# Attention logits from W times the attention vectors, and the maxima beside the projection

**Trace summary.** How to read it: one execution, slowest core, us unless ns; L and a number is a source line. 1 busy time by engine, 2 the same in 40 slices (tenths; PEclk the granted TensorE clock), 3 DMA queues, 4 the chain that set the end, 5 groups by cost and what they waited for, 6 DMA issues and landing times.

```text
span 3879.6 us, 43855 instructions
## 1 busy us (share of the span) xinstructions
PE 3192.3 (82%) x12823; PEld 1784.9 (46%) x12823; DVE 2325.0 (60%) x5535; ACT 1113.2 (29%) x2605; POOL 914.6 (24%) x1300
## 2 busy tenths in 40 slices
PE   5658699967999689998299999956498937997998
PEld 2224266632666434665244444423366415654444
DVE  5889899967999769997400000044765266733333
ACT  0558144420444303443011111122365005630000
POOL 4730466612666125663200000020000000000000
PEclk9989899988999889999599999978799968996999
DMA  3010444512544224443388888732101011000001
GB/s 80 3 36 2 127 132 132 132 41 79 141 132 133 65 60 130 133 132 93 117 319 314 304 320 299 284 134 105 55 1 51 0 49 55 1 30 25 22 32 37
DMA packets 143958, 420.64 MB, mean 108 GB/s; under 512 B 17825, under 2 KB 22664, under 8 KB 142985
## 3 DMA queue, kind: packets, MB, share of 16 engines
q1 hardware_dynamic: 93385, 262.69, 18.7%
q0 software_dynamic: 50224, 152.22, 15.0%
q10 hardware_dynamic: 144, 3.28, 0.2%
HBM read 387.91 MB, written 30.09 MB: 108 GB/s over the span
## 4 chain that ended last, share of the span: by engine, by line
PE 42%; DVE 10%; issue 5%; ACT 3%; DMA 1%; POOL 1%; DVEq 0%; POOLq 0%; SPq 0%; ACTq 0%; PEldq 0%
PE PS L1175 10%; PE PS L1254 6%; PE PS L1191 5%; PE PS L1036 4%; PE PS L1291 4%; PE PS L1298 4%; PE PS L1002 3%; DVE RO L1856 3%; ACT RB L951 2%; PE PS L1264 2%; DVE RB L1881 2%; DVE RO L1843 1%; DVE RO L1875 1%; PE PS L1003 1%; PE PS L1149 1%
## 5 line engine op out<-in xcount | busy, mean ns | idle before, releaser
L718 POOL DMA_INDIRECT XRT<-xl_d,idxr x423 | 413.5, 978 | 181.7 <-issue 115.5
L1002 PE MATMUL PS<-XRT,RO 128*128 x1584 | 436.2, 385 | 20.1 <-DVE RW L1471 8.5
L1254 PE MATMUL PS<-RA,RB 128*128 128x257 f32 x1600 | 401.6, 397 | 59.4 <-DVE RB L1881 56.7
L1036 PE MATMUL PS<-XRT,RW 128*128 128x257 f32 x1692 | 411.6, 384 | 22.1 <-DVE RA L1508 19.4
L1254 PEld LDWEIGHTS PS<-RA,RB 128*128 128x128 f32 x1600 | 289.1, 192 | 171.6 <-DVE RB L1881 101.3
L1036 PEld LDWEIGHTS PS<-XRT,RW 128*128 128x128 f32 x1692 | 314.4, 190 | 88.6 <-issue 17.8
L1474 DVE SCALAR_TENSOR_TENSOR RW<-RW,RB 128x512 f32<-128x512 f32 x528 | 342.8, 686 | 0.0
L1471 DVE TENSOR_TENSOR RW<-PS,XRT 128x512 f32<-128x512 f32 x423 | 281.4, 687 | 13.9 <-PE PS L1003 2.6
L1800 DVE TENSOR_TENSOR RA<-XRT,PS 128x512 f32<-128x512 f32 x54 | 37.1, 688 | 414.9 <-ACT XRT L888 414.9
L1508 DVE SCALAR_TENSOR_TENSOR RA<-RA,first,PS 128x514 f32 x264 | 197.6, 749 | 63.2 <-PE PS L1036 62.7
L1002 PEld LDWEIGHTS PS<-XRT,RO 128*128 128x128 bf16 x1584 | 144.5, 98 | 183.5 <-issue 23.6
(11 more groups left out here) (335 smaller groups left out, 4865.5 us busy)
## 6 DMA issues: line engine op xcount, KB each, us to landing
XRT<-in_L_ffn_w_down SPq DMA_DIRECT2D x27, 2048.0 KB, 12.0
RW<-in_L_ffn_w_gate SPq DMA_DIRECT2D x14, 2048.0 KB, 8.5
RW<-in_L_ffn_w_up SPq DMA_DIRECT2D x14, 2048.0 KB, 13.2
RA<-in_L_ffn_w_gate SPq DMA_DIRECT2D x13, 2048.0 KB, 8.6
RA<-in_L_ffn_w_up SPq DMA_DIRECT2D x13, 2048.0 KB, 13.2
XRT<-m_d SPq DMA_DIRECT2D x16, 640.0 KB, 8.9
RW<-in_L_ffn_W SPq DMA_DIRECT2D x16, 512.0 KB, 4.7
xl_d<-RA SPq DMA_DIRECT2D x6, 1290.0 KB, 6.2
```

The lines of the kernel that those rows point to most:

```text
L718: pool.indirect_dma_start(ring[u % (2 * SLOTS)], None, table, bass.IndirectOffsetOnAxis(ap=index, axis=0)).then_inc(s_g[c % SLOTS], 16)
L1002: mmul(b, onehots(i, t, 1), xr3f[:, bass.ds(n * (3 * D) + part * D, D)], start=(part == 0), stop=False)
L1036: last = mmul(bank(5 + half, HS), wring[:, t % 4, :], ring[t % (2 * SLOTS)][:, HS * half:HS * half + HS], start=(j == 0), stop=(j == 1))
L1254: last = mmul(bank(4 * (g % 2) + j, C + 1), wts[c % 3][:, j * P:j * P + P], hx4[:, s, h, :], start=(s == 0), stop=(s == NT - 1))
```

**Timings so far.**

| quantity | value |
|---|---|
| median of 3 runs | 3882.82 us (3879.98 to 3883.26) |
| the profiled execution | 3881.4 us, span 3879.6 us |
| busy: TensorE matmul, VectorE, ScalarE, GpSimd | 3192.3, 2325.0, 1113.2, 914.6 us |
| first projection, first to last tile | about 2597 to 2677 us of the span |
| first aggregation starts, ends | 2764, 2983 us |
| second projection starts | 2997.5 us |
| second aggregation starts | 3215.5 us |
| granted TensorE clock, 3180 to 3210 us | 0.50 |
| granted TensorE clock, 3210 to 3240 us | 0.83 |
| granted TensorE clock, 3240 to 3270 us | 1.00 |

**Task.**

```python
def gat_conv(x, src, dst, W, a_src, a_dst, bias):     # x:[n,d_in], W:[d_in,H*C]
    h = (x @ W).reshape(n, H, C)
    al_s = jnp.einsum('nhc,hc->nh', h, a_src)
    al_d = jnp.einsum('nhc,hc->nh', h, a_dst)
    e = leaky_relu(al_s[src] + al_d[dst], 0.2)
    emax = segment_max(e, dst, n)
    w = jnp.exp(e - emax[dst])
    denom = segment_sum(w, dst, n)
    alpha = w / denom[dst]
    out = segment_sum(h[src] * alpha[:, :, None], dst, n)
    return out.reshape(n, H * C) + bias
...
h = relu(gat_conv(x, src, dst, W1, a_src1, a_dst1, b1))      # d_in = 512
h = relu(gat_conv(h, src, dst, W2, a_src2, a_dst2, b2))      # d_in = 1024
return h @ Wfc + bfc
```

**Modification.** The logits of all rows are now made from x and the products W a, since (x W) a = x (W a). `attend` on VectorE multiplies each of the 4 or 8 blocks of W by the 8 vectors (32 products of 256 elements in the first layer, 64 in the second) into WA, 8 columns a block. TensorE multiplies WA by all transposed rows ahead of the projection (4 or 8 matmuls for each of three column chunks), ScalarE copies the three results to `alrows`, and the source logits go out and come back as rows from there. Ten small transposes behind tile 0 make the columns. VectorE's loop over tiles keeps only the masks (first layer), and the maxima follow without waiting for the projection, except that in the first layer they follow the last mask. The transpose of the maxima's results stands behind tile 9 in the first layer and tile 7 in the second (`MAXIMA_AT`). For the first layer the vectors are loaded earlier, into another place, and `attend` stands ahead of the sums of the gathered expert outputs; for the second layer the vectors are loaded at the same point as before, the end of the first aggregation, and TensorE waits for `attend` before it starts on the layer.

```diff
--- before.py
+++ after.py
@@ -22,6 +22,7 @@
 TILES = 2 * NSUP
 COLS = TILES + NT
 BYPE = 48
+MAXIMA_AT = (NT - 1, 7)
 BYACT = 4
 FIELDS = 9
 UN = 8
@@ -275,14 +276,18 @@
         countT = XRT[:, 0:NT * HALF].bitcast(I16).rearrange("p (s n) -> p s n", n=NP)
         ROx = RO[:, :].bitcast(F32)
         outs = ROx[:, 0:NT * HC].rearrange("p (n c) -> p n c", c=HC)
-        masked = [RO[:, 2 * o:2 * o + NP] for o in (6400, 7168)]
+        masked = [RO[:, 2 * 6400:2 * 6400 + NP], RB[:, 1280:1920].bitcast(BF16)]
         rowst = ROx[:, 7040:7168]
         wide = [ROx[:, 7168 + NP * u:7168 + NP * u + NP] for u in range(2)]
-        junk8 = RO[:, 2 * 9728:2 * 9728 + 8 * C].rearrange("p (j c) -> p j c", c=C)
+        junk8 = ROx[:, 10240:11264].rearrange("p (j c) -> p j c", c=C)
+        early = (ROx[:, 7168:7168 + HC], ROx[:, 7168 + HC:7168 + 2 * HC])
+        alrows = RB[0:2 * H, 0:NP]
+        WA = first[:, :, :].rearrange("p a s -> p (a s)")[:, 0:64].rearrange("p (c j) -> p c j", j=2 * H)
         gb = XRT[:, 6400:6400 + HC]
         bfc = XRT[:, 6400:6400 + D]
         srow = [RT[:, 2560 + NP * h:2560 + NP * h + NP] for h in range(H)]
         drow = [RT[:, 2560 + NP * (H + h):2560 + NP * (H + h) + NP] for h in range(H)]
+        seen = [drow, [ROx[:, 7168:8448], ROx[:, 8448:9728], ROx[:, 9728:11008], RB[:, 0:NP]]]
         arg = [ROx[:, 10240:10752], ROx[:, 10752:11264], RB[:, 1536:2048]]
         wts = [RB[:, 512 * u:512 * u + 512] for u in range(3)]
         al2 = sb("al2", [P, 4, H, NT])
@@ -454,6 +459,9 @@
         s_cbd = sem("s_cbd")
         s_dve = sem("s_dve")
         s_out = sem("s_out")
+        s_wa, wa0 = s_pa, BYPE
+        s_alc, alc0 = s_btd, HALVES
+        s_alk, alk0 = s_pc, 1
 
 
 
@@ -570,46 +578,48 @@
             reload(T0 - 1, (T0 - 1) % 2, False, False)
             store(T0 - 1, (T0 - 1) % 2)
 
-            def vectors(k):
+            def vectors(k, asv, adv):
                 sp.dma_start(asv, a[f"L1_gnn_a_src{k + 1}"].rearrange("h c -> (h c)").partition_broadcast(P)).then_inc(s_ga, 16)
                 sp.dma_start(adv, a[f"L1_gnn_a_dst{k + 1}"].rearrange("h c -> (h c)").partition_broadcast(P)).then_inc(s_ga, 16)
                 sp.dma_start(gb, a[f"L1_gnn_b{k + 1}"].partition_broadcast(P)).then_inc(s_ga, 16)
 
             sp.wait_ge(s_y, T0)
             sp.dma_start(W1, a["L1_gnn_W1"].rearrange("(c p) d -> p c d", p=P)).then_inc(s_gw, 16)
+            vectors(0, *early)
             sp.wait_ge(s_h, NT * 5)
-            vectors(0)
             sp.dma_start(x_d, XRT[:, 0:NT * D]).then_inc(s_xd, 16)
             for k in range(2):
                 if k:
 
                     sp.wait_ge(s_ag, CHUNKS1)
                     sp.wait_ge(s_gev, H * NT)
-                    vectors(1)
+                    vectors(1, asv, adv)
                     sp.wait_ge(s_tp, 7 * NT)
                     sp.dma_start(RO[:, 0:NT * NP], mask_d).then_inc(s_maskd, 16)
-                else:
+
+                sp.wait_ge(s_als, k + 1)
+                flat = al_d[k].rearrange("(a n) p -> a (n p)", n=NT)
+                sp.dma_start(flat, alrows[0:H, :]).then_inc(s_ald, 16)
+                sp.wait_ge(s_ald, 16 * (k + 1))
+                for h in range(H):
+                    if h == H - 1:
+                        sp.wait_ge(s_alc, alc0 + k + 1)
+                    sp.dma_start(seen[k][h], flat[h].partition_broadcast(P)).then_inc(s_srow[h], 16)
+                if k == 0:
                     sp.wait_ge(s_mask, NT)
                     sp.dma_start(mask_d, RO[:, 0:NT * NP]).then_inc(s_maskd, 16)
-
-                sp.wait_ge(s_als, k + 1)
-                sp.dma_start(al_d[k], rowst[0:H * NT, :]).then_inc(s_ald, 16)
-                sp.wait_ge(s_ald, 16 * (k + 1))
+                sp.wait_ge(s_ms, k + 1)
+                sp.dma_start(m_d[k], rowst[0:2 * H * NT, :]).then_inc(s_md_d, 16)
+                sp.wait_ge(s_md_d, 16 * (k + 1))
                 sp.wait_ge(s_proj, NT * (4 + k))
-                flat = al_d[k].rearrange("(a n) p -> a (n p)", n=NT)
+                below = m_d[k].rearrange("(a n) p -> a (n p)", n=NT)
                 for h in range(H):
-                    sp.dma_start(srow[h], flat[h].partition_broadcast(P)).then_inc(s_srow[h], 16)
+                    sp.dma_start(drow[h], below[h].partition_broadcast(P)).then_inc(s_drow[h], 16)
+                    sp.dma_start(srow[h], below[H + h].partition_broadcast(P)).then_inc(s_drow[h], 16)
                 if k == 0:
                     sp.dma_start(W2, a["L1_gnn_W2"].rearrange("(c p) d -> p c d", p=P)).then_inc(s_gw, 16)
                 else:
                     sp.dma_start(Wfc, a["L1_gnn_Wfc"].rearrange("(c p) d -> p c d", p=P)).then_inc(s_gw, 16)
-                sp.wait_ge(s_ms, k + 1)
-                sp.dma_start(m_d[k], rowst[0:2 * H * NT, :]).then_inc(s_md_d, 16)
-                sp.wait_ge(s_md_d, 16 * (k + 1))
-                below = m_d[k].rearrange("(a n) p -> a (n p)", n=NT)
-                for h in range(H):
-                    sp.dma_start(drow[h], below[h].partition_broadcast(P)).then_inc(s_drow[h], 16)
-                    sp.dma_start(srow[h], below[H + h].partition_broadcast(P)).then_inc(s_drow[h], 16)
             sp.wait_ge(s_ag, 2 * CHUNKS1)
             sp.dma_start(XRT[:, 0:NT * D], x_d).then_inc(s_xd, 16)
             sp.wait_ge(s_gev, 2 * H * NT)
@@ -921,6 +931,10 @@
             for k in range(2):
                 if k == 0:
                     widen(0)
+                act.wait_ge(s_alt, k + 1)
+                for q, (t0, w) in enumerate(CHUNKS):
+                    last = act.copy(alrows[:, t0:t0 + w], bank(4 + q, w)[0:2 * H, :])
+                last.then_inc(s_als, 1)
                 for n in range(NT):
                     if k == 0 and n + 1 < NT:
                         widen(n + 1)
@@ -933,10 +947,9 @@
                             act.wait_ge(s_ct, 3 * n + u + 1)
                             act.copy(countT[:, b0:b0 + nb, n * P:n * P + P],
                                      bank(4 + (3 * n + u) % 4, nb * P).rearrange("p (b t) -> p b t", b=nb)).then_inc(s_ctk, 1)
-                act.wait_ge(s_alt, k + 1)
-                act.copy(rowst[0:H * NT, :], bank(7, P)[0:H * NT, :]).then_inc(s_als, 1)
-                act.wait_ge(s_mt, k + 1)
-                act.copy(rowst[0:2 * H * NT, :], bank(7, P)[0:2 * H * NT, :]).then_inc(s_ms, 1)
+                    if n == MAXIMA_AT[k]:
+                        act.wait_ge(s_mt, k + 1)
+                        act.copy(rowst[0:2 * H * NT, :], bank(7, P)[0:2 * H * NT, :]).then_inc(s_ms, 1)
 
                 for c in range(CHUNKS1):
                     h, q, n = c // 30, c // 10 % 3, c % 10
@@ -1217,6 +1230,11 @@
             for k in range(2):
                 pe.wait_ge(s_gw, 16 * (k + 1))
                 pe.wait_ge(s_tpc, 5 * NT + 2 * NT * k)
+                pe.wait_ge(s_wa, wa0 + k + 1)
+                for q, (t0, w) in enumerate(CHUNKS):
+                    for c in range((4, 8)[k]):
+                        last = mmul(bank(4 + q, w)[0:2 * H, :], WA[:, c, :], xTg[:, c, t0:t0 + w], start=(c == 0), stop=(c == (4, 8)[k] - 1))
+                last.then_inc(s_alt, 1)
                 for n in range(NT):
                     if n >= 2:
                         pe.wait_ge(s_h2, NT * k + n - 1)
@@ -1226,7 +1244,14 @@
                             last = mmul(bank(2 * (n % 2) + side), xTg[:, c, n * P:n * P + P], w[:, c, 512 * side:512 * side + 512],
                                         start=(c == 0), stop=(c == kc - 1))
                     last.then_inc(s_proj, 1)
+                    if n == 0:
+                        pe.wait_ge(s_als, k + 1)
+                        for m in range(NT):
+                            last = nc.tensor.transpose(bank(7)[:, 2 * H * m:2 * H * m + 2 * H], alrows[:, m * P:m * P + P], ident[0:2 * H, 0:2 * H])
+                        last.then_inc(s_alc, 1)
                     if k == 0:
+                        if n == 1:
+                            pe.wait_ge(s_alk, alk0 + 1)
                         pe.wait_ge(s_cf, n + 1)
                         for u, (b0, nb) in enumerate(BLOCKS):
                             if 3 * n + u >= 4:
@@ -1235,13 +1260,12 @@
                                 last = nc.tensor.transpose(bank(4 + (3 * n + u) % 4)[:, j * P:j * P + P],
                                                            wide[n % 2][:, (b0 + j) * P:(b0 + j) * P + P], ident)
                             last.then_inc(s_ct, 1)
+                    if n == MAXIMA_AT[k]:
+                        if k == 0:
+                            pe.wait_ge(s_ctk, 3 * NT)
+                        pe.wait_ge(s_mn, k + 1)
+                        nc.tensor.transpose(bank(7, P)[0:2 * H * NT, :], al2[:, 1:3, :, :].rearrange("p a h n -> p (a h n)"), ident).then_inc(s_mt, 1)
                 pe.wait_ge(s_h2, NT * (k + 1))
-                pe.wait_ge(s_ctk, 3 * NT)
-                pe.wait_ge(s_rows, NT * (4 + k))
```

(51 more changed lines are left out.)

**Predicted.** The prediction saw TensorE idle between projection and aggregation, with row logits and maxima on the chain of waits. Gains of 16 and 32 us sum to 48, less 4: 3839 us, range 3822 to 3862.

**Outcome.** Faster: a run takes 1.2% less time than it did.

The changed kernel takes 3836.03 us (median; 3835.0 to 3838.83, four runs), a ratio of 0.9883 to the kernel before, with a 95% interval of 0.9866 to 0.99. The kernel before had 3882.27 us in the same comparison, so this is 46 us or 1.2% less, clear of the interval; 3839 us was predicted. The span of its profiled execution is 3835.2 us against 3879.6.

The account below looks back on a forecast made before the run.

Parts of the forecast that it names:

- Second layer: forecast 32 us: Second attention layer: all maxima fit under ten projection tiles; aggregation at 3183 instead of 3215.5, gain 32 us.
- vectors landing, then 64 products: Second layer, before TensorE starts: about 6 us for the vectors to land and 23 of VectorE products.
- TensorE's logits, small transposes, cold start: Second layer, on TensorE: 17 us of logits, and 4 for a cold start and the small transposes.
- ten projection tiles: Second layer's projection: ten tiles of 13.98 us, counted as 138 us, with all maxima fitting under them.
- load of the shifted rows to the first matmul: Second layer's tail from load to first aggregation: claimed unchanged, 3215.5 - 3205.8 = 9.7 us.
- The prediction's case against itself: Second layer: new 16 us wait drops TensorE's clock to 0.50 through the projection, some 150 us, 3990 us; slower 0.04.
- First layer: forecast 16 us: First attention layer: maxima, still behind the last mask, start 22 us earlier, less 6 charged for products; gain 16 us.
- 2678.5: First layer's first maxima: forecast at 2672.5 instead of 2694.3, before the 6 us charged for products.
- charged 6 us for the products ahead of the gathered sums: Before the first layer: 12 us of VectorE products run partly in its idle time, so only 6 are charged.
- 2 us from 2661.5: First layer, after tile 7, done near 2661.5: 2 us allowed for widening and mask before the maxima.
- Logits and the small transposes: First layer, on TensorE: about 9 us for the logits, 1280 columns at 0.44 us per 512-column instruction.
- The four microseconds taken off: Whole kernel: 4 us taken off the 48 us gain for added transfers beside the gathers and for copies.

**Why the prediction was right: two layers and their terms.**

**Main cause.** The gain comes from the 57 us of masked maxima of the second layer, which now run on VectorE while TensorE projects. With only those put back behind the projection, the kernel took 3897.05 us instead of 3836.03, slower than the 3880.25 us of the kernel before. Moving the logits is what makes the overlap possible; with the maxima held in both layers it cost 28 us (3908.65). Taking VectorE's products out of its loop over tiles gave nothing by itself: a tile of the first projection, with its count transposes, took 7.96 us before and after.

**Second layer: forecast 32 us, measured 34.** From the request for the vectors to the first aggregation matmul the kernel before took 230.7 us and the changed one 196.8. Between the end of the projection and the load of the shifted rows there were 70.7 us before (the last products and the trip of the logit rows 10.4, the maxima 56.6, the rest 3.7) and 0.4 after; ahead of the projection 36 us were added. The terms, by the chain of waits:

| term | predicted | measured |
|---|---|---|
| vectors landing, then 64 products | 29 us | 28.8 us (6.6 + 22.2) |
| TensorE's logits, small transposes, cold start | 21 us | 19.8 us (19.07 + 0.71) |
| ten projection tiles | 138 us | 137.7 us |
| load of the shifted rows to the first matmul | 9.7 us | 9.75 us |

The products were rightly priced by the time that a row of them took and not by the duration of one: each shows 0.42 us and an accumulator read 0.08, but they pass one in 0.347 us (22.23/64), as in the loop that they replace (28.4/80 = 0.355). The three loads of 512 KB landed 6.5 us after the first was issued. By the Trainium skill's page "SBUF — State Buffer", section "The DMA setup-cost knee", a transfer costs about 2 us and its bytes at 436 GB/s, an estimate of 5.6 us if these 1.57 MB are taken as one transfer. This trace shows 0.9 us more.

**The clock fell, but did not stay down.** The prediction's case against itself was that TensorE's new idle time would leave it at 1.2 GHz through the second projection. The stretches of the changed kernel (window, busy us and instructions of TensorE, its weight loads, VectorE, ScalarE, GpSimd, then the granted clock, DMA share, GB/s):

```profile
2985.00:3002.00 17.00, 0.19 (x2) 0.00 (x0) 16.99 (x100) 0.83 (x2) 0.00 (x0) 0.61 0.49 193
3002.00:3012.00 10.00, 9.80 (x19) 1.94 (x20) 0.00 (x0) 0.00 (x0) 0.00 (x0) 0.81 0.00 0
3002.00:3004.00 2.00, 1.80 (x3) 0.40 (x4) 0.00 (x0) 0.00 (x0) 0.00 (x0) 0.50 0.00 0
3004.00:3006.00 2.00, 2.00 (x4) 0.28 (x2) 0.00 (x0) 0.00 (x0) 0.00 (x0) 0.57 0.00 0
3006.00:3008.00 2.00, 2.00 (x6) 0.45 (x5) 0.00 (x0) 0.00 (x0) 0.00 (x0) 1.00 0.00 0
3012.00:3022.00 10.00, 10.00 (x32) 3.01 (x31) 0.00 (x0) 0.69 (x2) 0.00 (x0) 1.00 0.01 2
3130.00:3160.00 30.00, 29.82 (x71) 12.89 (x69) 0.00 (x0) 2.33 (x4) 0.00 (x0) 1.00 0.01 1
```

TensorE waited 17 us for the products (the prediction said 16) and was granted 0.61 there in the mean. It began the logits at 0.50, and from 3006 us on it was granted 1.00, through the whole projection. The page "TensorE: Matmul & The Clock Gate" of the Trainium skill, section "What's actually happening", gives two levels, 1.2 GHz for an idle array and 2.4 GHz for a busy one. The trace agrees: the windows show 0.50 and 1.00, and the 0.81 over 10 us is the mean of a stretch at each. The whole cost is in the logits: their 48 instructions hold as many columns as 40 of the projection's, which pass in 0.437 us each, 17.5 us; they took 19.07, so the cold start cost 1.6 us. In the variants the same logits took up to 20.3 us, so it varies.

**First layer: forecast 16 us, measured 11.2; this term was mis-sized.** The mechanism was right: the maxima stay exposed behind the last mask, and start 11.2 us earlier (2683.1 instead of 2694.3), no more. The prediction put them at 2678.5. Three parts make up the 4.6 us between 2678.5 and 2683.1:

- The start of the layer was charged 6 us for the products ahead of the gathered sums, and it was 9.4 (TensorE began at 2606.7 instead of 2597.3). The prediction took the other half of the 12 us of products to fit into time in which VectorE had waited for the gathers. But the products wait for the weights, both vectors and the bias together, and beside the gathers these landed only at 2563.5, where the first sum had begun at 2557.4 before. (The bias, which the products do not use, was the last to land; the second vector was there at 2561.0.) Then 11.2 us of products and 14.6 us of sums ran back to back, to 2589.3, where the norm had begun at 2580.3. With the products moved between the second and third of five groups of sums, the norm began at 2587.4 and the total did not change, 3836.27 us: the place of the products is not all of it, since the first two gathered groups themselves came 1.5 to 2.7 us later than in the kernel before. That the added loads delayed them is likely, but no run leaves out the loads alone.
- From the end of tile 7 to the first maximum 4.05 us passed, not 3.4. The prediction counted 2 us from 2661.5, where VectorE took up tile 7; TensorE had ended that tile at 2660.1. In those 4.05 us ScalarE copies the tile out and casts its counts before it widens those of the last tile, and the mask follows.
- Logits and the small transposes took 9.5 us, not 9.

**The four microseconds taken off were in the wrong places.** They stood for slower transfers and copies throughout. Up to the second aggregation nothing of the kind was lost beyond the misses above: it starts 45.5 us earlier. The medians differ by 46 us and the spans by 44.4, so 1.1 us of the spans' difference is lost behind that start. That the total came within 3 us is partly luck: the first layer gave nearly 5 us less than forecast and the second nearly 2 us more, and the 4 set aside for another reason took up the difference.

**What the first layer leaves.** With each tile's four maxima taken right behind its mask, the kernel took 3794.44 us, 42 us less than the changed one, and the first aggregation began at 2707.7 us instead of 2753.3 (2.2 us of that had come from an earlier start of the whole stage). The order of the first layer's two loops held back nearly as much time as the whole change brought.

**What to carry to other kernels.**

A block of work that is hidden under another engine is worth the time that leaves the chain of waits, and what must be done first to free it is subtracted: here 61 us for the second layer's overlap and 12 for the first's, against 28 us for the logits that made both possible. Look for the last input that each piece really needs: a loop that starts behind the last of ten masks is worth splitting so that it starts behind the first. And when an engine is given work "in its idle time", check that this work's own operands have landed when the idle time begins.

**What the runs showed of the hardware.**

What a load takes depends on what the DMA engines carry beside it. The three loads of 512 KB were issued within 2 us of each other in both layers. In the first, behind 2 MB of weights and beside the gathers, with the DMA engines' share at 1.01 to 1.03 from 2550 to 2565 us, they landed about 2.6 us apart and the last of them 15.8 us after its issue. In the second layer of the changed kernel, with nothing else in flight, they landed about 1.3 us apart and the last 5.7 us after its issue. That last landing, of the bias, varied from 5.55 to 7.11 us between the kernels run here, as much as a gain of 2 us further up, while the second vector took 4.7 to 5.0 us in all of them. The products wait for the bias only because all three loads count on one semaphore; what a wait without it would give, no run shows.
